# Two attentions with additive masks: the mask of some heads moves from TensorE to GpSimd and VectorE

**Profile.** How to read it: one execution, slowest core, us unless ns; L and a number is a source line. 1 busy time by engine, 2 the same in 40 slices (tenths; PEclk the granted TensorE clock), 3 DMA queues, 4 the chain that set the end, 5 groups by cost and what they waited for, 6 DMA issues and landing times. The chain is left out here.

```text
span 1190.1 us, 19179 instructions
## 1 busy us (share of the span) xinstructions
PE 1120.6 (94%) x7157; PEld 720.2 (61%) x7178; DVE 548.0 (46%) x1534; ACT 455.2 (38%) x626; POOL 417.7 (35%) x454
## 2 busy tenths in 40 slices
PE   7899999998899999999899999999986899999996
PEld 4553333332578888888674333333325899999996
DVE  4568787875641111111357767666407112121211
ACT  4457667776441111111143565555654011111110
POOL 4347888784047782000013000000201233333331
PEclk9889999998999999999989999999998899999999
DMA  8634222002266954353177222100004999989970
GB/s 218 155 96 82 41 40 41 1 1 79 98 213 164 356 203 153 141 194 71 48 235 161 41 41 38 34 12 1 1 1 164 307 376 349 333 304 310 311 231 2
DMA packets 88551, 168.02 MB, mean 141 GB/s; under 512 B 11026, under 2 KB 61412, under 8 KB 86036
## 3 DMA queue, kind: packets, MB, share of 16 engines
q1 hardware_dynamic: 79860, 155.24, 41.7%
q0 software_dynamic: 6048, 8.28, 2.9%
q10 hardware_dynamic: 2560, 3.41, 1.0%
HBM read 148.09 MB, written 19.54 MB: 141 GB/s over the span
## 5 line engine op out<-in xcount | busy, mean ns | idle before, releaser
L1453 ACT ACTIVATE prob<-st_ps 128x1024 f32<-128x1024 f32 x256 | 254.0, 1022 | 169.0 <-PE st_ps L1321 105.0
L246 DVE CUSTOM_DVE_ANT_0 junk<-s_ps,bias_rows,mx 128x512 f32<-128x512 f32 x240 | 170.5, 748 | 53.9 <-PE s_ps L231 53.1
L231 PE MATMUL s_ps<-k_stack,q_stack 97*128 97x512 bf16 x476 | 177.7, 386 | 7.0 <-ACT q_stack L275 5.4
L246 DVE CUSTOM_DVE_ANT_0 junk<-s_ps,bias_rows 128x512 f32<-128x512 f32 x236 | 154.9, 688 | 60.1 <-PE s_ps L231 59.4
L1311 PE MATMUL st_ps<-q_stack,k_stack 100*128 100x512 bf16 x512 | 171.9, 385 | 4.7 <-ACT prob L1453 2.5
L1868 PE MATMUL h_ps<-expert_in,w 128*128 (+1 forms) x704 | 153.4, 379 | 1.7 <-DMA w<-in_w 1.0
L1337 PE MATMUL o_ps<-prob,v_unit 128*32 128x512 f32 x1024 | 140.7, 606 | 8.4 <-DVE prob L1484 4.4
L1868 PEld LDWEIGHTS h_ps<-expert_in,w 128*128 128x128 f32 (+1 forms) x704 | 131.4, 187 | 22.3 <-issue 2.4
L1271 POOL TENSOR_TENSOR prob<-prob,keep_cols 128x1024 int32<-128x1024 int32 x56 | 132.3, 2364 | 30.8 <-ACT prob L1453 30.8
L231 PEld LDWEIGHTS s_ps<-k_stack,q_stack 97*128 97x128 bf16 x476 | 45.3, 98 | 140.4 <-DVE mx L246 84.0
L2303 ACT ACTIVATE silu<-gu_ps 128x512 f32<-128x512 f32 x46 | 27.5, 597 | 227.3 <-PE gu_ps L2240 227.3
(11 more groups left out here) (353 smaller groups left out, 1294.5 us busy)
## 6 DMA issues: line engine op xcount, KB each, us to landing
wg<-in_gateT SPq DMA_DIRECT2D x23, 1024.0 KB, 6.3
wu<-in_upT SPq DMA_DIRECT2D x23, 1024.0 KB, 9.1
wd<-in_downT SPq DMA_DIRECT2D x23, 1024.0 KB, 12.7
w<-in_w SPq DMA_DIRECT2D x16, 1368.0 KB
w<-in_w SPq DMA_DIRECT2D x8, 1280.0 KB
k_stack<-k_scr SPq DMA_DIRECT2D x16, 384.0 KB, 5.0
k_stack<-k_scr SPq DMA_DIRECT2D x16, 256.0 KB, 5.7
k_scr<-k_parts SPq DMA_DIRECT2D x24, 128.0 KB, 2.7
```

The source lines that it names most:

```text
L231: pe.matmul(self.ps[:, self.bank("job", u, j)], stack(self.pr.Q[b], MROW, i % 2, h, slice(qt * P, (qt + 1) * P)), stack(self.pr.K[b], MROW ...
L246: self.pr.nc.vector.tensor_tensor_reduce(out=self.junk[:, self.bank("job", u, j)], in0=self.ps[:, self.bank("job", u, j)], in1=self.m.bias ...
L1453: nc.scalar.activation(prob[:, kt % 2, 2 * hp:2 * hp + 2], st_ps[:, 2 * hp:2 * hp + 2], ACT.Exp).then_inc(exp_done, 1)
```

**Timings so far.**

| what | value |
|---|---|
| time, median of 3 runs | 1187.74 us (1185.92 to 1192.19) |
| profiled execution's own time | 1191.78 us |
| its span | 1190.1 us |
| PE / PEld busy | 1120.6 / 720.2 us |
| DVE / ACT / POOL busy | 548.0 / 455.2 / 417.7 us |
| ACT exponentials, L1453, 128x1024 | x256, mean 1022 ns |
| POOL multiply by the mask, L1271, 128x1024 | x56, mean 2364 ns |
| first loop of steps | 81.0 to about 300 us |
| second loop of steps, from its first score to its last exponential (L1453, starts) | 641 to 885.8 us |

**Reference program.**

```python
# first attention (L0): boolean mask, True = forbidden
scores = einsum('bhqd,bhkd->bhqk', Q, K) / sqrt(16)
scores = where(mask, -inf, scores)
attn_w = softmax(scores, axis=-1)            # NaN -> 0
# second attention (L1): additive f32 mask [512, 1024], one for all heads and batches
scores = einsum('bhtd,bhsd->bhts', q, k) * 16 ** -0.5
scores = scores + attn_mask[None, None, :, :]
scores = where(pad, -inf, scores)
probs = softmax(scores, axis=-1)
# both
out = einsum('bhts,bhsd->bhtd', probs, v) ... @ Wo.T + bo ;  x = x + out
```

**Patch.** In units 0 to 6 of the second attention head 0 gets no mask matmuls. ScalarE copies its raw scores to SBUF, GpSimd adds the mask there, and ScalarE takes the exponential of the sum in place in the next step, before those of head 1 (alone) and of heads 2 and 3. In the last unit of both attentions VectorE adds the mask to heads 0 and 1 from PSUM to SBUF and ScalarE takes their exponential from there, after that of heads 2 and 3. The f32 mask columns are loaded to the buffers of y and yT, so the warming matmuls read x. Only the last step of each last unit keeps all of its mask matmuls.

```diff
--- before.py
+++ after.py
@@ -1078,6 +1078,12 @@
         for part in range(3):
             sp.dma_start(m.bias3[32 * part:32 * part + 32], t["mask_scr"][part]
                          .rearrange("(j r) k q -> r j (k q)", r=32)).then_inc(m.bias3_in, 16)
+        sp.wait_ge(self.norm.s_tr, NT // 2)
+        sp.wait_ge(self.ready, self.NQ)
+        sp.wait_ge(ahead.old_ready, 1)
+        for i in range(2):
+            sp.dma_start(m.cols[i], t["amaskT"].rearrange("(t p) k -> p t k", p=P)[:, i * KT // 2:(i + 1) * KT // 2]
+                         ).then_inc(m.cols_in[i], 16)
         for i in range(1, NG):
             for b in range(B):
                 self.send(sp, i, b)
@@ -1176,17 +1182,21 @@
         pool_step, sp_step = (pr.sem(f"{x}_step{l}") for x in ("pool", "sp"))
         evac_done, v_copied = (pr.sem(f"{x}{l}") for x in ("evac_done", "v_copied"))
         v_ready, v_read, v_sum = (pr.sem(f"{x}{l}") for x in ("v1_ready", "v1_read", "v1_sum"))
-        kept, kept_last = pr.sem(f"kept{l}"), pr.sem(f"kept_last{l}")
+        kept, masked = pr.sem(f"kept{l}"), pr.sem(f"masked{l}")
         if l == 0:
             keep_cols = pr.sb(c, "keep_cols", [P, KT, SQ], I32)
             keep_made = pr.sem("keep_made")
         def unbiased(u, kt, h):
 
-            if l == 1 or (u == NU - 1 and kt == KT - 1):
+            if u == NU - 1 and kt == KT - 1:
                 return False
-            return h < (3 if u == NU - 1 else 2)
+            return h < (1 if l == 1 and u < NU - 1 else 2)
 
         if l == 1:
+            m.cols = [pr.y[:].rearrange("p t d -> p (t d)").rearrange("p (t q) -> p t q", q=SQ),
+                      pr.yT[:].rearrange("p t n -> p (t n)").rearrange("p (t q) -> p t q", q=SQ)]
+            m.cols_in = [pr.sem(f"cols1_in{i}") for i in range(2)]
+            raw_ready, raw_done, summed, first_exp = (pr.sem(x) for x in ("raw_ready", "raw_done", "summed", "first_exp"))
             ask = Queries(pr, c, m, prob, row.ps, st_ps)
             ahead = RouterAhead(pr, c, 1, m, row.junk, row.ps[:, 2], o_ps[:, 0, 64:72], o_ps[:, 0])
 
@@ -1271,20 +1281,34 @@
                     nc.gpsimd.tensor_tensor(pair, pair, keep_cols[:, kt].unsqueeze(1).broadcast_to([P, 2, SQ]),
                                             ALU.mult).then_inc(kept, 1)
 
+                def add_mask(u, kt):
+
+                    n = u * KT + kt
+                    pool.wait_ge(m.cols_in[kt // 4], 16)
+                    pool.wait_ge(raw_done, n + 1)
+                    passed(pool, pool_step)
+                    one = prob[:, n % 2, 0]
+                    nc.gpsimd.tensor_tensor(one, one, m.cols[kt // 4][:, kt % 4], ALU.add).then_inc(summed, 1)
+
                 for u in range(NU - 1):
                     if l == 0:
                         for kt in range(KT):
                             keep(u, kt)
-                            if kt == (2 if u == 0 else 0):
+                            if kt == 0:
                                 values(u + 1, *divmod(u + 1, B))
-                            if kt == 1:
+                            if kt == (1 if u else 2):
                                 row.cut(pool, u + 1, (u + 1) % B, 0)
-                            if kt == 4:
+                            if kt == (4 if u else 5):
                                 row.cut(pool, u + 1, (u + 1) % B, 1)
                     else:
-                        values(u + 1, *divmod(u + 1, B))
-                        row.cut(pool, u + 1, (u + 1) % B, 0)
-                        row.cut(pool, u + 1, (u + 1) % B, 1)
+                        for kt in range(KT):
+                            add_mask(u, kt)
+                            if kt == 0:
+                                values(u + 1, *divmod(u + 1, B))
+                            if kt == (1 if u else 2):
+                                row.cut(pool, u + 1, (u + 1) % B, 0)
+                            if kt == (4 if u else 5):
+                                row.cut(pool, u + 1, (u + 1) % B, 1)
 
                 pool.wait_ge(m.wo_in, 16)
                 nc.gpsimd.tensor_tensor(pr.x[:], pr.x[:], m.bo[:].unsqueeze(1).broadcast_to([P, NT, D]),
@@ -1303,15 +1327,25 @@
 
                 def head_scores(u, kt, h):
                     i, b = divmod(u, B)
-                    if h % 2 == 0:
-                        pe.wait_ge(exp_done, u * 16 + kt * 2 + h // 2 + 1)
-                        if kt == 0:
-                            row.written(pe, u, h // 2)
+                    n, last = u * KT + kt, u == NU - 1 and kt > 0
+                    if last and h == 0:
+                        pe.wait_ge(masked, kt)
+                    elif last and h == 2:
+                        pe.wait_ge(exp_done, 2 * n + 1)
+                    elif l == 1 and h == 0:
+                        if n:
+                            pe.wait_ge(raw_done, n)
+                    elif h == (l, 2)[h // 2]:
+                        pe.wait_ge(exp_done, 2 * n + h // 2 + 1)
+                    if kt == 0 and h % 2 == 0:
+                        row.written(pe, u, h // 2)
                     alone = unbiased(u, kt, h)
                     mm = pe.matmul(st_ps[:, h], stack(K[b], ROWS, i % 2, h, slice(kt * P, (kt + 1) * P)),
                                    stack(Q[b], ROWS, i % 2, h, slice(0, SQ)), start=True, stop=alone)
                     if alone and h == 1:
                         mm.then_inc(st_ready, 1)
+                    elif alone and l == 1 and u < NU - 1:
+                        mm.then_inc(raw_ready, 1)
 
                 def head_bias(kt, h):
                     if l == 0:
@@ -1326,10 +1360,8 @@
                 def weigh(u, kt):
 
                     pe.wait_ge(exp_done, u * 16 + 2 * kt + 4)
-                    if l == 0 and u < NU - 1:
-                        pe.wait_ge(kept, u * KT + kt + 1)
-                    elif l == 0 and kt < KT - 1:
-                        pe.wait_ge(kept_last, 2 * kt + 2)
+                    if u < NU - 1:
+                        pe.wait_ge(first_exp if l else kept, u * KT + kt + 1)
                     if kt == 0:
                         pe.wait_ge(evac_done, u + 2)
                         pe.wait_ge(v_copied, u + 1)
@@ -1351,7 +1383,7 @@
                 def stay_warm(n):
 
                     for _ in range(n):
-                        pe.matmul(o_ps[:, 0, 0:D], pr.ident[:], pr.yT[:, 0, 0:D], start=True, stop=True)
+                        pe.matmul(o_ps[:, 0, 0:D], pr.ident[:], pr.x[:, 0], start=True, stop=True)
 
                 if l == 1:
                     stay_warm(8)
@@ -1360,7 +1392,7 @@
                     ahead.new_part(pe)
                     pe.wait_ge(ask.norm.s_yT, NT // 2)
                     for _ in range(3):
-                        pe.matmul(row.ps[:, 2, 0:D], pr.ident[:], pr.yT[:, 0, 0:D], start=True, stop=True)
+                        pe.matmul(row.ps[:, 2, 0:D], pr.ident[:], pr.x[:, 0], start=True, stop=True)
                 pe.wait_ge(load[0], 16 * N_DMA)
                 if l == 0:
                     pe.sem_inc(row.ready, 32 + len(plan[-1, 0]))
@@ -1402,7 +1434,8 @@
                         head_scores(u, kt, 3)
                         row.scores(pe, jobs[2:3])
                         for h in range(HG):
-                            head_bias(kt, h)
+                            if not unbiased(u, kt, h):
+                                head_bias(kt, h)
                     if u + 1 < NU and kt in TURN_AT:
                         row.turn(pe, u + 1, TURN_AT.index(kt))
                     if kt or u:
@@ -1444,14 +1477,45 @@
                     act.wait_ge(pv_done, u * 8 + KT + 2)
                     nc.scalar.activation(m.out[:, i, b], o_ps[:, 0], ACT.Copy).then_inc(evac_done, 1)
 
+                def exps(n, hp):
+                    act.wait_ge(st_ready, 2 * n + hp + 1)
+                    nc.scalar.activation(prob[:, n % 2, 2 * hp:2 * hp + 2], st_ps[:, 2 * hp:2 * hp + 2],
+                                         ACT.Exp).then_inc(exp_done, 1)
+
+                def raw_out(n):
+                    act.wait_ge(raw_ready, n + 1)
+                    nc.scalar.activation(prob[:, n % 2, 0], st_ps[:, 0], ACT.Copy).then_inc(raw_done, 1)
+
+                def first_head(n):
+                    act.wait_ge(summed, n + 1)
+                    nc.scalar.activation(prob[:, n % 2, 0], prob[:, n % 2, 0], ACT.Exp).then_inc(first_exp, 1)
+
+                def second_head(n):
+                    act.wait_ge(st_ready, 2 * n + 1)
+                    nc.scalar.activation(prob[:, n % 2, 1], st_ps[:, 1], ACT.Exp).then_inc(exp_done, 1)
+
+                def exps_masked(n, kt):
+                    act.wait_ge(masked, kt + 1)
+                    nc.scalar.activation(prob[:, n % 2, 0:2], prob[:, n % 2, 0:2], ACT.Exp).then_inc(exp_done, 1)
+
                 for u in range(NU):
                     for kt in range(KT):
-                        for hp in range(2):
-                            if hp == 0:
```

(41 more changed lines are left out.)

**Estimate beforehand.** TensorE was taken to bound the second attention's loop (busy 181.30 of 184 us). Terms -12 -4 -5 +3, nothing net for ScalarE, gave about -18 to -19 us: 1169 us, 8 in 10 between 1161 and 1178.

**Outcome.** Run time went down by 2.5%.

The changed kernel takes 1160.55 us (median of 4 runs, 1158.38 to 1162.20) against 1188.8 us for the kernel before in the same series. The ratio is 0.9751, with a 95% interval of 0.9724 to 0.9778: faster by 28.3 us.

A forecast was written before the change was run, and what follows sets the result against it.

The forecast's parts named there:

- the mask products that TensorE no longer makes: Second attention: four of a step's sixteen mask products go, 0.22 us in each of 56 steps, 12.3 us less.
- nothing net for ScalarE: Second attention: an earlier exponential cuts TensorE's wait; ScalarE's row writes and evacuations give about that back; no net change.
- 3 us lost: Loading 2 MB of mask columns while the DMA engines are full, needed by GpSimd in the first step: 3 us lost.
- a block between VectorE and GpSimd: First attention's last unit: a VectorE multiply held up beside GpSimd's addition to x; PSUM as source saves 4 us.
- a shorter chain: First attention's last unit: the shorter chain saves 1 us more.
- the strongest way to the other side: VectorE and GpSimd block each other on f32 operands every step: VectorE 3.1 to 4.3 us, about 1215 us; slower 0.04.
- The window that I had cited: Profile window: VectorE did not slow beside a GpSimd busy 4.80 us of 6.00, with f32 mask rows.
- The last unit of the second attention: Half its mask products go and VectorE's addition replaces one ScalarE wait: steps 3.26 to 2.6 us, 4 us less.

**Why the gain was larger than forecast.**

The forecast was 1169.0 us (1161 to 1178). It was added up from 12.3 us for the mask products that TensorE no longer makes, nothing net for ScalarE's new work, 4 us and 5 us for the two last units, and 3 us lost to a load; measured were 1160.55 us against 1188.8. The direction and the main cause were right: **TensorE bounds the second attention, and the mask products that left it are the largest part of the gain**. A plain step went from 3.70 to 3.47 us. With the masks of those units all back on TensorE it took 3.70 again and the kernel 1175.01 us. With only four redundant mask products put into each step of the changed kernel it took 3.68 us, and the loop 11.6 us more. That term was 12.3 us and is 11.6.

**The step that failed first was "nothing net for ScalarE".** The forecast said that an exponential ending earlier would take away some of TensorE's wait, and that ScalarE's writes of the row maxima and its evacuations would give that back. They gave nothing back: the new order of ScalarE's work brought 6.3 us more, from units 0 to 6 of the second attention. Most of it stands in the two steps of a unit that follow the transposition of the row maxima: 4.52 us before, 3.91 after, of which 0.22 are the products. In the kernel before, both exponentials of a step, 1.94 us, began behind the mask products, and the write of the row maxima (1.02 us) behind them, while TensorE waited for the PSUM bank that the write frees. The change moved ScalarE's work for head 0 to the start of a step, where ScalarE had been idle 1.76 us. The write ended 3.01 us after the first mask product, not 3.70. With the redundant products in, TensorE's work is that of before and a unit still takes 30.4 us, not 31.2: so this part comes from the order and its waits, and not from the products. In the kernel before, putting the write ahead of the exponentials brought nothing (1193.35 us, a unit 31.7): with the same ScalarE work behind the mask products the wait only moved. What I had done was to count ScalarE's total, 1.94 to 2.9 us a step. What mattered was how much of it stands behind the last product and ahead of what TensorE needs next, and that fell.

**The second step that failed was the load, 3 us lost.** No cost can be seen. The DMA engines were indeed full (share 0.99 to 1.06 there), but the first half landed at 627.1 us and its first use was at 632.9. With a quarter of the load the opening and the first unit were no shorter (28.9 and 35.0 us against 27.5 and 35.0). I had read a full DMA share as lost time and had not set the landing against the first use.

**The last unit of the first attention was mis-sized, and one reason for it was wrong.** Forecast were 4 us for a block between VectorE and GpSimd and 1 us for a shorter chain; measured are 6.2 us (24.4 to 18.2), or 5.9 with the unit ahead of it, and 6.1 of them are the block. In the kernel before, with nothing changed but GpSimd's long addition of the output bias to x held back until VectorE had finished, the unit took 18.3 us. So the chain through PSUM gave next to nothing. The block costs more than the 3.97 us that TensorE waited, because the granted TensorE clock went down with it, to 0.5, the lower of its two levels (1.2 GHz): in the kernel before it read 0.65 from 279 to 282 us and 0.50 from 282 to 285, and eight value products took 1.93 us in place of 1.06. How much more varies: with the same code the unit took 23.4 to 24.4 us in three kernels, so that the miss against the forecast of 5 us is in part chance. The page "SBUF — State Buffer" of the Trainium skill, section "SBUF: two separate sides", says that a VectorE operation with two SBUF inputs and a GpSimd operation that reads SBUF exclude each other for the whole instruction. The trace agrees: the multiply with two SBUF inputs took 5.00 us, and 0.69 without company, and GpSimd's addition 5.54 us, against 4.56 us beside the additions that replaced the multiplies. By the same rule the operations with one input in PSUM should go on, and they do: VectorE's addition from PSUM took 1.22 us beside GpSimd's 4.56 us addition. They are also another operation, and no run separates that from the place of the input.

**By the same rule the strongest way to the other side did not come.** I had priced it at 1215 us: VectorE's row maxima blocked by GpSimd in every step. They read one input from PSUM and stayed at 748 and 688 ns, the numbers of before, with GpSimd busy 45% of the loop. The window that I had cited against this danger shows VectorE busy 6.00 of 6.00 us, which does not say how long an operation takes; the durations do.

**The last unit of the second attention** was right: forecast 2.6 us a step and 4 us in all, measured 2.56 us and 4.8 us. With this unit alone put back as before, it took 24.1 us again in place of 19.3.

The terms as measured: 11.6 for the products and 6.3 for the order of ScalarE's work, 4.8 and 5.9 in the last units, 0 for the load: 28.6 us, against 28.3 us by the times.

**What to carry to other kernels.**

When work leaves the bounding engine, do not compare only the totals of the engines that take it: set down what stands between the bounding engine's last product and the buffer that it needs next, and see whether the new work goes in front of that or into it. Here ScalarE got 38 us more of work, and the loop still gained 6.3 us beyond what TensorE's products gave, because less of ScalarE's work stood in that place. The same idea with two heads, whose 128x1024 copy and exponential end later in the step, and with the value products reordered for it, took 1169.8 us, 9 us more than the changed kernel. Price a block between engines by the wait and by the lower clock that can come with it, and look for the first use of a load before charging for it.

**What the runs showed of the hardware.**

- In the kernel that gives GpSimd the masks of two heads, a wrong wait was worth 202 us (1372.22 against 1169.79): TensorE idle in each step, and for what it did run a granted clock of 0.63 to 0.73 in place of 1.00.
- Holding GpSimd's addition back took 6.1 us from the unit, and the kernel gained 0.7 us by the medians. TensorE began 3.7 instead of 1.5 us after the start of the last evacuation, the granted clock was 0.54 in the 6 us behind it, where before it was 1.00, and the first expert's product came 4.9 us later after that evacuation. A gap made 2.2 us longer at the boundary of two stages cost 4.9 us.
- In the changed kernel from 668 to 808 us ScalarE's exponential in place in SBUF (128x512) takes 623 ns, and its copy from PSUM 599 ns: half of a 128x1024 exponential (1018 ns) and about 0.1 us more. GpSimd's addition of 128x512 f32 with two SBUF inputs takes 1.28 us, and that of 128x1024 2.38 us in the kernel with two heads on GpSimd.
- The opening of this kernel varies by up to 9 us between executions (107.0 to 116.0 us to the evacuation of the first unit), while units 1 to 5 of either loop repeat within 0.1 us in the changed kernel and in the kernel before.
